# The last five chunks' rows reach the batch's features by one-hot products

## The edit

For the last three groups (chunks of `LATE_CH`, five in all) the kernel writes zeros into the table early in layer two instead of the groups' rows, and the gathers wait for the first 11 groups' writes and for the zeros. The context indices are also loaded as a row of 1536 numbers on every partition; VectorE makes from them, for each of the five chunks, a one-hot matrix (node of the chunk x place in the batch). The rows of the three groups are split into three bf16 parts and multiplied by the one-hot matrices on TensorE (5 x 12 matmuls of 128x128 by 128x96), in PSUM; VectorE sums the parts (`sum_late`) and adds them to the gathered features (`add_late`) before the transpose. The run-up at the end of layer two, matmuls whose result is not used, has 6 matmuls instead of 36. The parts of the diff that only serve the second branch (taken for edge lists that don't fit the plan) are left out.

```diff
@@ -90,7 +90,7 @@
 FIRST_PACE = {3: (1, 1, 1, 1), 4: (8, 10, 13, 16)}
 LAG = 3
 SPILL_PARTS = 4
-RUN_UP = (8, 12, 36)
+RUN_UP = (8, 12, 6)
 AHEAD_OF = {1: 12, 3: 6}
 LOAD_PARTS = 4
 FC_PART = 1568
...
+ADD_AT, TURN_AT, MIX_AT = 6, 8, 10
+ORDER_TAIL = (2, 1, 0)
 
 
 def scale_of(g):
@@ -382,12 +385,27 @@
         featT = at(E0 + 4 * RES_B, BATCH * 4, F32)
         xt = at(E0 + 4 * RES_B + BATCH * 4, 4 * GC * D * 4, F32).rearrange("p (k h f) -> p k h f", k=4, f=D)
 
+        LATE_G = 3
+        LATE_CH = [first_chunk(g) + dd for g in ORDER_TAIL for dd in range(chunks_of(g))]
+        LATE0 = E0 + 4 * RES_B + BATCH * 4 + 4 * GC * D * 4
+        ctx_f = at(LATE0, BATCH * CTX * 4, F32)
+        late_y = at(LATE0 + BATCH * CTX * 4, len(LATE_CH) * D3 * 2, BF16).rearrange("p (j k f) -> p j k f", k=3, f=D)
+        zero_x = at(LATE0 + BATCH * CTX * 4 + len(LATE_CH) * D3 * 2, GC * D * 4, F32).rearrange("p (h f) -> p h f", f=D)
+        assert LATE0 + BATCH * CTX * 4 + len(LATE_CH) * D3 * 2 + GC * D * 4 <= PARTS0 and BATCH * CTX * 4 <= PART_B
+        ctx_i = at(PARTS0, BATCH * CTX * 4, I32)
+        ctx_neg = at(E0, BATCH * CTX * 4, F32)
+        late_hot = at(E0, len(LATE_CH) * BATCH * CTX * 2, BF16).rearrange("p (j m q) -> p j m q", m=BB * CTX, q=P)
+        assert len(LATE_CH) * BATCH * CTX * 2 <= 4 * RES_B
+        late_f = y_s[:].rearrange("p k n -> p (k n)")[:, 0:BB * CTX * D].rearrange("p (b n) -> p b n", b=BB)
+
         pp = [ctx.enter_context(nc.psum_tensor(f"pp{k}", [P, 2 * BANK], F32)) for k in range(3)]
         psY = ctx.enter_context(nc.psum_tensor("psY", [P, BANK], F32))
         psX = ctx.enter_context(nc.psum_tensor("psX", [P, BANK], F32))
         ps = [pp[k // 2][:, k % 2 * BANK:(k % 2 + 1) * BANK] for k in range(4)]
         bank = lambda n: pp[n % BANKS // 2][:, n % 2 * BANK:(n % 2 + 1) * BANK]
 
+        late_ps = [pp[k][:, BANK:BANK + CTX * D3] for k in range(3)] + [pp[2][:, BANK - CTX * D3:BANK]]
+        ctx_in, zero_set, zero_out, hots_set, late_set, late_done, late_sum, feat_full = map(sem, ("ctx_in", "zero_set", "zero_out", "hots_set", "late_set", "late_done", "late_sum", "feat_full"))
         counts_of = lambda s: psY[:, ROWS * s:ROWS * (s + 1)] if s < BB else pp[2][:, ROWS * (s - BB):ROWS * (s - BB + 1)]
         glue_ps = pp[2][:, BANK:2 * BANK]
         tables = sem("tables")
@@ -661,8 +679,12 @@
                             pool.sem_inc(g_turn, 1)
                             nc.gpsimd.indirect_dma_start(g_rows[j], None, messages,
                                 bass.IndirectOffsetOnAxis(ap=g_stage[:, j:j + 1], axis=0)).then_inc(g_rows_in[j], 16)
-            for k in range(4):
-                pool.wait_ge(table_out[k], 16 * len(range(k, NG, 4)))
+                for k in range(4):
+                    pool.wait_ge(table_out[k], 16 * len(range(k, NG, 4)))
+            with pool.Else():
+                for k in range(4):
+                    pool.wait_ge(table_out[k], 16 * len(range(k, NG - LATE_G, 4)))
+                pool.wait_ge(zero_out, 16 * LATE_G)
             for b in range(BB):
                 for c in range(CTX):
                     nc.gpsimd.indirect_dma_start(feat[:, b, D * c:D * (c + 1)], None, table,
@@ -794,7 +816,12 @@
                 act.dma_start(table[c * P:(c + w) * P, :].rearrange("(h l) f -> l h f", l=P), xt[:, i % 4, 0:w, :]).then_inc(table_out[i % 4], 16)
 
             with act.If(is_bad == 0):
-                for i, g in enumerate(ORDER):
+                act.dma_start(ctx_i, context_idx.rearrange("(o p) c -> o (p c)", o=1).to_broadcast((P, BATCH * CTX))).then_inc(ctx_in, 16)
+                act.wait_ge(zero_set, 1)
+                for g in ORDER_TAIL:
+                    c, w = first_chunk(g), chunks_of(g)
+                    act.dma_start(table[c * P:(c + w) * P, :].rearrange("(h l) f -> l h f", l=P), zero_x[:, 0:w, :]).then_inc(zero_out, 16)
+                for i, g in enumerate(ORDER[:NG - LATE_G]):
                     write_table(i, g)
             with act.Else():
                 for layer in range(2):
@@ -1204,7 +1231,33 @@
 
                 V.tensor_tensor(x, x, dis_w(first_chunk(g), chunks_of(g)), ALU.mult).then_inc(table_ready, 1)
 
+            def clamp_context():
+
+                dve.wait_ge(ctx_in, 16)
+                link(V.tensor_copy(ctx_f, ctx_i))
+                link(V.tensor_scalar(ctx_neg, ctx_f, 0.0, float(N), ALU.is_lt, ALU.mult))
+                link(V.tensor_tensor(ctx_f, ctx_f, ctx_neg, ALU.add))
+                link(V.tensor_scalar(ctx_f, ctx_f, 0.0, float(N - 1), ALU.max, ALU.min))
+
+            def late_one_hot(j):
+
+                ins = V.tensor_scalar(late_hot[:, j, :, :], ctx_f.rearrange("p (q m) -> p m q", m=BB * CTX), float(LATE_CH[j] * P), chan[:, 0:1],
+                                      ALU.subtract, ALU.is_equal)
+                if j == len(LATE_CH) - 1:
+                    ins.then_inc(hots_set, 1)
+
+            def split_late(g, x):
+
+                j = LATE_CH.index(first_chunk(g))
+                y = late_y[:, j:j + chunks_of(g), :, :]
+                link(V.tensor_tensor(x, x, dis_w(first_chunk(g), chunks_of(g)), ALU.mult))
+                for part in range(2):
+                    link(V.tensor_copy(y[:, :, part, :], x))
+                    link(V.tensor_tensor(x, x, y[:, :, part, :], ALU.subtract))
+                V.tensor_copy(y[:, :, 2, :], x).then_inc(late_set, 1)
+
             with dve.If(is_bad == 0):
+                V.memset(zero_x, 0.0).then_inc(zero_set, 1)
                 for i, g in enumerate(ORDER):
                     x = xt[:, i % 4, 0:chunks_of(g), :]
                     if i >= 4:
@@ -1213,7 +1266,14 @@
                     V.tensor_reduce(x, thirds_of(pp[i % 3], chunks_of(g)), axis=AX.X, op=ALU.add).then_inc(y2_read, 1)
                     dve.wait_ge(y2_read, i + 1)
                     link(V.scalar_tensor_tensor(out=x, in0=x, scalar=1 / UNIT, in1=own(g), op0=ALU.mult, op1=ALU.add))
-                    to_table(g, x)
+                    if i >= NG - LATE_G:
+                        split_late(g, x)
+                    else:
+                        to_table(g, x)
+                    if i == 2:
+                        clamp_context()
+                    if 2 < i < 3 + len(LATE_CH):
+                        late_one_hot(i - 3)
             with dve.Else():
                 V.memset(g_zero, 0.0)
                 V.memset(g_src[:, EC:GT], 0)
@@ -1280,12 +1340,30 @@
 
                 dve.wait_ge(feat_mixed, b + 1)
                 V.tensor_scalar(featT[0:CTX * D, b * P:(b + 1) * P], psX[0:CTX * D, b % 2 * P:(b % 2 + 1) * P], bias2[:, 0:1], None, ALU.add).then_inc(feat_ready, 1)
+            def sum_late(b):
+
+                dve.wait_ge(late_done, b + 1)
+                V.tensor_reduce(late_f[:, b, :].rearrange("p (c f) -> p c f", c=CTX), late_ps[b].rearrange("p (c k f) -> p c f k", c=CTX, k=3),
+                                axis=AX.X, op=ALU.add).then_inc(late_sum, 1)
+
+            def add_late(b):
+
+                dve.wait_ge(late_sum, b + 1)
+                dve.wait_ge(rows_in[b], 16 * CTX)
+                V.tensor_tensor(feat[:, b, 0:CTX * D], feat[:, b, 0:CTX * D], late_f[:, b, :], ALU.add).then_inc(feat_full, 1)
+            sum_late(0)
+            add_late(0)
             copy_features(0)
+            sum_late(1)
             mix_features(0)
+            sum_late(2)
+            sum_late(3)
             dve.wait_ge(fc_in, 48 * -(-N // FC_PART))
             n = 0
             for b in range(BB):
                 for c, w in NCH:
+                    if c == NCH[ADD_AT][0] and b + 1 < BB:
+                        add_late(b + 1)
                     if c == NCH[TURN_AT][0] and b + 1 < BB:
                         copy_features(b + 1)
                     if c == NCH[MIX_AT][0] and b + 1 < BB:
@@ -1481,6 +1559,20 @@
             pe.wait_ge(bad_set, 1)
             is_bad = nc.tensor.value_load(bad[:], min_val=0, max_val=1)
 
+            def late_rows(i):
+
+                g = ORDER[i]
+                pe.wait_ge(late_set, i - (NG - LATE_G) + 1)
+                for dd in range(chunks_of(g)):
+                    j = LATE_CH.index(first_chunk(g)) + dd
+                    last = j == len(LATE_CH) - 1
+                    for b in range(BB):
+                        for c in range(CTX):
+                            ins = MM(late_ps[b][:, c * D3:(c + 1) * D3], late_hot[:, j, b * CTX + c, :], late_y[:, j, :, :].rearrange("p k f -> p (k f)"),
+                                     start=(j == 0 and c == 0), stop=(last and c == CTX - 1))
+                        if last:
+                            ins.then_inc(late_done, 1)
+
             with pe.If(is_bad == 0):
                 for i, g in enumerate(ORDER):
                     c = chunks_of(g)
@@ -1494,7 +1586,12 @@
                         for dd in range(c):
                             ins = spread(tile, 1, place2[i], b * c + dd, c)
                     ins.then_inc(y2_done, 1)
```

(19 more changed lines are left out.)

## What the kernel has to compute

```python
def gcn_conv(x, W, b, src, dst, n):
    ...
    msgs = h[s] * norm[:, None]
    out = jax.ops.segment_sum(msgs, d, num_segments=n)
    return out + b

user_vec = user_emb[user_idx]
g = jax.nn.relu(gcn_conv(service_emb, W1, b1, src, dst, NUM_SERVICES))
g = gcn_conv(g, W2, b2, src, dst, NUM_SERVICES)
ctx = g[context_idx].reshape(context_idx.shape[0], -1)   # 512 x 3 rows of 32
x = jnp.concatenate([user_vec, ctx], axis=1)             # 512 x 128
return x @ fc_W + fc_b                                   # 512 x 6250
```

## Baseline

| | before |
|---|---|
| time, median of 3 runs | 774.37 us (771.99 to 775.28) |
| the profiled execution: time / span | 773.34 us / 771.5 us |
| TensorE matmul busy | 590.4 us (77%) |
| VectorE busy | 598.8 us (78%) |
| ScalarE busy | 422.0 us (55%) |
| GpSimd busy | 183.9 us (24%) |
| 12 gathers from the table (L668) busy | 11.3 us |
| mean granted TensorE clock | 0.884 of full speed |

### One profiled run, no edit

One profiled execution on the slowest core, in us unless ns is written; L12 is line 12 of the kernel. 1 busy time (PEld: TensorE's weight loads), 2 busy tenths in 40 slices (PEclk: granted clock), 3 DMA queues, 4 the chain that ended last, 5 costly groups with the idle time before them and its releaser, 6 DMA issues.

```text
span 771.5 us, 21867 instructions
## 1 busy us (share of the span) xinstructions
PE 590.4 (77%) x9504; PEld 554.2 (72%) x9504; DVE 598.8 (78%) x1436; ACT 422.0 (55%) x770; POOL 183.9 (24%) x181
## 2 busy tenths in 40 slices
PE   0404672676939735477699999999999999997997
PEld 0304672676928625477699999999999999997543
DVE  9999999988999999787999999999984211111386
ACT  4992398797989111247588888888877000000000
POOL 1100000000000200377776676666400000000500
PEclk9955795977968965589899999999999999999999
DMA  7000000000000000235356565555100999859386
GB/s 127 2 0 1 1 2 0 1 2 1 2 3 2 5 0 1 58 91 174 111 199 209 201 215 205 196 193 199 64 3 3 364 414 405 295 167 285 70 325 284
DMA packets 39143, 94.13 MB, mean 122 GB/s; under 512 B 19097, under 2 KB 21843, under 8 KB 39044
## 3 DMA queue, kind: packets, MB, share of 16 engines
q1 hardware_dynamic: 24340, 74.28, 25.9%
q0 software_dynamic: 5216, 9.91, 6.3%
q10 hardware_dynamic: 9488, 8.52, 3.5%
HBM read 48.50 MB, written 44.18 MB: 120 GB/s over the span
## 4 chain that ended last, share of the span: by engine, by line
PE 54%; DVE 32%; ACT 6%; issue 3%; POOL 2%; DMA 2%; SPq 0%; DVEq 0%; POOLq 0%
PE pp L1423 17%; PE pp L1441 13%; PE psY L1441 13%; DVE arena L953 11%; DVE arena L954 10%; PE pp L1542 6%; ACT arena L704 5%; PE psY L1339 2%; POOL arena L648 2%; DVE arena L940 2%; PE pp L1359 2%; DMA arena<-ordered_keys,window 1%; DVE arena L951 1%; PE psX L1410 1%; DVE arena L952 1%
## 5 line engine op out<-in xcount | busy, mean ns | idle before, releaser
L781 ACT ACTIVATE arena<-pp 128x512 uint16<-128x512 f32 x308 | 171.9, 584 | 42.0 <-PE pp L1423 38.8
L648 POOL DMA_INDIRECT arena<-ordered_keys,window x147 | 162.8, 1107 | 129.6 <-DMA ordered_keys<-arena 62.0
L1423 PE MATMUL pp<-arena 128*128 128x128 fp8e4 (+1 forms) x2401 | 188.5, 220 | 6.4 <-DVE arena L1133 6.4
L704 ACT ACTIVATE arena<-arena,neg_word 128x780 fp8e4<-128x780 bf16 (+1 forms) x200 | 170.3, 943 | 10.6 <-PE psY L1339 10.6
L1441 PE MATMUL psY<-arena 128*128 128x96 bf16 x2401 | 150.0, 206 | 4.1 <-ACT y_s L765 3.2
L1423 PEld LDWEIGHTS pp<-arena 128*128 128x128 fp8e4 (+1 forms) x2401 | 147.5, 97 | 7.0 <-issue 6.1
L1441 PEld LDWEIGHTS psY<-arena 128*128 128x128 fp8e4 x2401 | 122.8, 98 | 4.6 <-ACT arena L781 4.3
L1132 DVE TENSOR_SCALAR arena<-arena 128x384 int32<-128x384 int32 (+5 forms) x224 | 110.1, 492 | 8.6 <-PE pp L1423 8.5
L1441 PE MATMUL pp<-arena 128*128 128x96 bf16 x2401 | 104.0, 206 | 8.0 <-issue 8.0
L953 DVE TENSOR_TENSOR arena<-arena 128x832 f32<-128x832 f32 (+4 forms) x121 | 107.6, 889 | 3.1
L1441 PEld LDWEIGHTS pp<-arena 128*128 128x128 fp8e4 x2401 | 102.6, 98 | 9.4 <-issue 9.3
(11 more groups left out here) (205 smaller groups left out, 542.5 us busy)
## 6 DMA issues: line engine op xcount, KB each, us to landing
arena<-adjacency_spill SPq DMA_DIRECT2D x32, 784.0 KB, 10.5
adjacency_spill<-arena SPq DMA_DIRECT2D x24, 768.0 KB
adjacency_spill<-arena SPq DMA_DIRECT2D x8, 832.0 KB
out_dram<-arena SPq DMA_DIRECT2D x12, 512.0 KB, 3.0
out_dram<-arena ACTq DMA_DIRECT2D x8, 512.0 KB, 3.4
arena<-adjacency_spill SPq DMA_DIRECT2D x8, 392.0 KB, 4.7
arena<-ordered_keys,window POOLq DMA_INDIRECT x147
arena<-in_L_rec_fc_b_dram SPq DMA_DIRECT2D x3, 784.0 KB, 12.6
```

Source lines behind the costliest of these rows:

```text
L648: nc.gpsimd.indirect_dma_start(gath[:, k, q, :], None, ordered, bass.IndirectOffsetOnAxis(ap=window[:, q, d:d + 1], axis=0)).then_inc(gat[ ...
L704: ins = nc.scalar.activation(cols8[n % BUFS][:, 4 * u:4 * u + 4, 0:c1 - c0], high4[:, :, c0:c1], ACT.Sign, bias=neg_word[:, u:u + 1], satu ...
L781: nc.scalar.mul(adj16[g % SLOTS][:, m0 * P:m1 * P], bank(gp)[:, 0:(m1 - m0) * P], PAIR_SCALE).then_inc(evicted, 1)
L1423: ins = MM(bank(gp)[:, (n - n0) // 2 * P:((n - n0) // 2 + 1) * P], src_hot(h, n - a), dst_hot(h, n - a), start=n % 2 == 0, stop=n % 2 == 1 ...
```

## Timing with the edit

About level: a run takes 0.46% more time than it did.

| | before | changed |
|---|---|---|
| time, median of 42 runs each | 774.09 us | 778.20 us |
| ratio to the kernel before, 95% interval | | 1.0046 (1.0032 to 1.0059) |
| the profiled execution: time / span | 773.34 / 771.5 us | 780.9 / 779.1 us |
| VectorE busy | 598.8 us | 616.0 us |
| start of layer two (its first product) | 600.35 us | 603.84 us |

The changed kernel is slower by 0.46%, about 3.6 us. The two profiled executions differ by more (7.6 us of span): 3.5 us before layer two, where the change has not begun to act, 1.06 us inside layer two before the 11th group, and 3.05 us in the tail. From layer two's start to the 11th group's reduction the four traces with the change took 97.6 to 98.1 us and the four without it 96.9 to 98.9 us, so the change costs nothing visible there. The ratio is the measure of the change; the traces say where it arises.

The account below looks back on a forecast made before the run. Bound by the chain from last table write through gathers, transpose and mixing to the final layer, itself TensorE-bound. 774.37 - 0.6 (earlier start) + 0.4 (slower clock), with a little for the measured middle: 773.8 us, range 770.4 to 776.0.

Parts of the forecast that it names:

- the last 0.4 us down to 773.8: Whole kernel: the forecast allowed only "a little for the measured middle" between its summed terms and 773.8 us.
- The gathers are still held by the 11th group's table write: End of layer two: write beside fc_b's load takes 15.7 us, lands at 714.2; first gather at 714.9, 0.9 us earlier.
- The final layer starts 0.6 us earlier by the gathers and the add: Start of final layer: gathers 0.9 us earlier, the added DVE add costs 0.3 us, so about 0.6 us earlier.
- Transpose and mixing 0.4 us longer: Before the final layer: TensorE idles from about 716 to 720, its clock falls sooner, transpose and mixing some 0.4 us longer.
- The 3 us at half clock behind the final layer's start remain as they are: Beginning of the final layer: the half-clock stretch of 3 us was expected to remain.
- Slower would need longer gaps between layer two's last products: End of layer two: slower needs longer instruction-fetch gaps such as the 2.36 us one at 707.04; chance of slower 0.10.
- The rival that the prediction named: Write lands soon after 702, gathers hide fully, final layer starts 4.1 us earlier: 770.3 us; chance of clearly faster 0.20.

## Review

### Why the prediction was wrong

The prediction was 773.8 us, range 770.4 to 776.0, with a chance of 0.70 for a change within 0.5%. Measured were 778.2 us, slower by 0.46% (ratio 1.0046, 1.0032 to 1.0059): still within 0.5%, but above the range, and a change that is clear of the noise. The sum of the forecast, 774.37 - 0.6 + 0.4, is 774.2; the last 0.4 us down to 773.8 were taken off without a term.

**The main cause of the measured outcome is the shortened run-up**, the matmuls without a use that keep TensorE busy ahead of the final layer. Before, 36 of them kept it busy until 720.2 us, just before the first transpose at 721.0. The change leaves 6, so TensorE is idle for 5.6 us, the granted clock falls to 0.50 before the transpose, and stays there 4.6 us into the final layer. Filling the idle stretch of the changed kernel with 20 matmuls, all else kept, brought the ratio from 1.0046 to 1.0007 (0.9988 to 1.0027); shortening the run-up in the kernel before, and nothing else, gave 1.0034 (1.0008 to 1.0060).

Point by point, in the profiled pair (the tail is the stretch from the reduction of the 11th of layer two's 14 groups to the end of the span, 74.25 us before and 77.30 us changed):

- *The gathers are still held by the 11th group's table write.* Right. It took 15.9 us to land (forecast 15.7), and the gathers started 0.46 us earlier, counted from the 11th group's reduction (forecast 0.9). With fc_b's load (3.1 MB, issued just before it) moved behind the write it landed in 6.9 us. The Trainium skill, page "DMA: Bandwidth & Descriptors", section "Queues, rings and completion order", says that each DMA engine takes turns between the queues that have work, packet by packet. The 15.9 us for 64 KB beside the load and 6.9 us without it agree with that; the taking of turns itself no trace here shows.
- *The final layer starts 0.6 us earlier by the gathers and the add.* That size was right where the clock was held: with the 20 matmuls more it started 24.79 us behind the 11th group's reduction, against 25.39 us before, with the gathers 0.95 us earlier and the add and its hand-over 0.33 us longer. In the changed kernel it started 1.39 us later: gathers -0.46, landing of the third gather +1.06 (3.56 for 2.50 us; 2.3 to 2.5 us in four further traces, so probably a spread of single transfers), the add and its hand-over +0.37, transpose and mixing at half clock +0.43. They sum to 1.40.
- *Transpose and mixing 0.4 us longer.* Right: 0.43 us.
- *The 3 us at half clock behind the final layer's start remain as they are.* This is the step that failed: the clock's price was put at 0.4 us, with nothing for the final layer. The half-clock stretch there was 4.6 us (728.58 to about 733.2), and the first block of the final layer (16 matmuls) took 9.37 us for 8.70, and 7.11 with the clock held. With TensorE idle for longer in front of it, the clock came back later. And the 3 us at half clock of the kernel before were taken as given, from one trace. In another trace of it, with only eight unused semaphores added, they are missing: the clock stayed at 1.00 and the first block took 7.10 us.
- *Missing from the sum:* 1.0 us at the end of the program. The last store lands in 3.7 us in all four traces with the change and in 2.8 us in all four without it; why is not shown.
- *Slower would need longer gaps between layer two's last products.* The two gaps were 1.88 and 2.63 us for 1.82 and 2.36, and lay outside the chain; the loss came from elsewhere.

So the tail's 3.05 us are 1.39 before the final layer, 0.67 in its first block and 0.99 in the rest, nearly all at the end. Of the profiled pair the clock explains 1.1 us directly (0.43 and 0.67); against the other trace, where the clock didn't fall before the change, it would be 2.7 us (0.43 and 2.27). The timed experiments put 2.6 us (run-up alone) and 3.0 us (idle stretch filled) on it, with intervals about 2 us to either side. That lies near the second figure, but how often the clock falls in the kernel before isn't known from two traces. Single traces are no measure below 2 us here.

The rival that the prediction named, an early landing that hides the gathers and gains 4.1 us, did not occur. Made to occur by loading only a sixteenth of fc_b in the changed kernel, it gave a tail 3.2 us shorter and a ratio of 0.9986 (0.9960 to 1.0012), that is, no gain clear of the noise.

What stays open: layer two began at 600.9 to 604.6 us in four traces with the change and at 599.2 to 601.8 us in four without it, 2.8 us apart in the mean. The instructions before it do the same work. The traces part before 400 us; from there to 550 us all have the clock at 1.00 and the same pace. The order in which the eight reach layer two is the order of their granted clock between 380 and 390 us: 1.00 and 1.00, 0.94, 0.92, 0.88, 0.86, then 0.75 in the changed kernel and 0.71. So the shift goes with the clock of a stretch that no edit touches. Whether the clock is its cause, and whether the changed kernels fall into the late start more often or by chance, was not tested, and part of the 3.6 us may lie there.

### What to carry to other kernels

Before work is taken off a chain to let transfers start earlier, look up the landing time of the last transfer that they still wait for: here one 64 KB write beside a 3.1 MB load took 15.9 us and kept the gathers where they were. A run-up has to reach to the first matmul behind it: with 5.6 us of idleness the granted clock was 0.50 at the transpose, with none it stayed at 1.00, and with 0.7 to 0.8 us it fell in one trace and not in another. Shorten it only by what the start has really moved, and read the granted clock before and after that start in more than one trace. A start moved to the end of a branch also meets the gap with which the engines leave it (2.8 us here, 6.6 us beside a load).

### What the runs showed of the hardware

- VectorE stood 2.83 us without a wait when it left its branch, in two traces alike, 2.97 us with the small load, and 6.59 us where fc_b's load ran at that time.
- A 16 KB write to HBM landed in 2.19 us on quiet queues and in 8.64 us beside fc_b's load; a gather of 128 rows in 3.2 us (median) and 7.2 us.
- The half clock lasted 4.6 us into the final layer after 5.6 us of idleness, 4.8 us in the kernel before with the short run-up, and 3.2 us in the kernel before, where TensorE had been busy until 0.8 us before the transpose. With eight unused semaphores added to that kernel (busy until 0.67 us before it), and with the engine busy until the transpose, it did not fall there.
